# Two graph layers on eight cores: the order of the feature loads, and who does the biases and the small layer-norm operations

### What is the reference?

```python
h = relu(layernorm(x))                      # x: 4096 x 128, adj: 4096 x 4096, f32
inv_deg = 1.0 / (sum(adj, axis=1) + beta)
x = x + inv_deg[:, None] * (adj @ h + beta[:, None] * h) @ kernel + bias

h = relu(layernorm(x))
m = h @ W_msg + b_msg
gates = sigmoid((m @ W_q) @ (m @ W_k).T / sqrt(128) + gate_bias) * adj * adj
u = relu(concatenate([h, gates @ m], axis=1) @ W_upd + b_upd)
x = x + layernorm(u) * gamma + beta_ln
```

### Which lines change?

SyncE loads the second feature group right behind the first, ahead of the kept quad; the other six come in three loads of two groups (512 KB each) after quads 0, 2 and 4 of block 0, where each had been a load of its own after quads 0 (two of them) to 5. The weights come one quad later. GpSimd adds the bias to all eight feature groups in block 1, at units 0, 1, 2, 3, 6, 9, 14 and 15, where it had added one in each block at unit 3. Of the normaliser of a block, ScalarE now adds epsilon to the variances and negates the means, at unit 9; GpSimd does the power and the product, at unit 8 instead of 7. The last block's normalisers, and those of the features and of the output, stay on GpSimd.

```diff
-X_AFTER_QUAD = {0: (1, 2), 1: (3,), 2: (4,), 3: (5,), 4: (6,), 5: (7,)}
-WEIGHTS_AFTER_QUAD = 7
+X_LOADS = ((0,), (1,), (2, 3), (4, 5), (6, 7))
+X_LOAD_AFTER_QUAD = {0: 2, 2: 3, 4: 4}
+WEIGHTS_AFTER_QUAD = 8
...
-POOL_RSTD = 7
-POOL_BIAS = 3
+POOL_RSTD = 8
+ACT_VARIANCE = 9
+POOL_BIAS = (0, 1, 2, 3, 6, 9, 14, 15)
...
-            def load_x(g):
-                sp.dma_start(group_cols(x1, g), group_cols(x, g)).then_inc(x_landed[g], 16)
+            def load_x(n):
+                first = GROUP_START[X_LOADS[n][0]]
+                end = GROUP_START[X_LOADS[n][-1]] + GROUP_SIZE[X_LOADS[n][-1]]
+                sp.dma_start(x1[:, first:end, :], x[:, first:end, :]).then_inc(x_landed[n], 16)
 
             load_x(0)
+            load_x(1)
...
-                for g in X_AFTER_QUAD.get(d, ()):
-                    load_x(g)
+                if d in X_LOAD_AFTER_QUAD:
+                    load_x(X_LOAD_AFTER_QUAD[d])
...
+            def variance(e):
+                act.wait_ge(consts_ready, 4)
+                act.wait_ge(stats_ready, LN_FIRST + e + 1)
+                act.activation(LN_BLOCK[2], LN_BLOCK[1][:, :, 1], ACT.Identity, bias=epsilon[:, 0:1]).then_inc(
+                    block_eps_added, 1)
+                act.activation(LN_BLOCK[4], LN_BLOCK[1][:, :, 0], ACT.Copy, scale=-1.0).then_inc(block_mean_negated, 1)
...
+                if k == ACT_VARIANCE:
+                    variance(e)
...
-                dve.wait_ge(x_landed[g], 16)
+                dve.wait_ge(x_landed[x_load_of(g)], 16)
...
+            def on_pool(n):
+
+                return n - LAST if n >= LN_FIRST + LAST else n
+
             def inv_std(n, ln, shifted):
                 rows_n = ln[2].shape[1]
                 pool.wait_ge(stats_ready, n + 1)
                 pool.tensor_scalar(ln[2], ln[1][:, :, 1], LN_EPS, None, ALU.add).then_inc(eps_added, 1)
                 if shifted:
                     pool.tensor_scalar(ln[4], ln[1][:, :, 0], -1.0, None, ALU.mult).then_inc(mean_negated, 1)
-                pool.wait_ge(eps_added, n + 1)
+                pool.wait_ge(eps_added, on_pool(n) + 1)
                 pool.tensor_tensor(ln[3], ln[2], minus_half[:, 0:rows_n], ALU.pow).then_inc(rstd_ready, 1)
+
+            def shift(n, ln):
+                pool.wait_ge(rstd_ready, n + 1)
+                pool.tensor_tensor(ln[4], ln[4], ln[3], ALU.mult).then_inc(shift_ready, 1)
 
             def normaliser(n, ln):
                 inv_std(n, ln, True)
-                pool.wait_ge(rstd_ready, n + 1)
-                pool.wait_ge(mean_negated, n + 1)
-                pool.tensor_tensor(ln[4], ln[4], ln[3], ALU.mult).then_inc(shift_ready, 1)
+                pool.wait_ge(mean_negated, on_pool(n) + 1)
+                shift(n, ln)
+
+            def block_normaliser(e):
+                pool.wait_ge(block_eps_added, e + 1)
+                pool.tensor_tensor(LN_BLOCK[3], LN_BLOCK[2], minus_half[:, 0:QUAD], ALU.pow).then_inc(rstd_ready, 1)
+                pool.wait_ge(block_mean_negated, e + 1)
+                shift(LN_FIRST + e, LN_BLOCK)
...
-                    if k == POOL_BIAS:
-                        add_bias(b)
+                    if b == 1 and k in POOL_BIAS:
+                        add_bias(POOL_BIAS.index(k))
                     if b > 0 and k == POOL_RSTD:
-                        normaliser(LN_FIRST + b - 1, LN_BLOCK)
+                        block_normaliser(b - 1)
```

More of the change, by code:

```diff
@@ L159, in gnn_kernel @@
         ones = sb("ones", [P, 1])
+        epsilon = sb("epsilon", [P, 1])
         ones_row = sb("ones_row", [1, P])
@@ L183, in gnn_kernel @@
         scr = pb("scr", [P, W])
-        x_landed = [sem(f"x_landed{g}") for g in range(GROUPS)]
+        x_landed = [sem(f"x_landed{n}") for n in range(len(X_LOADS))]
         w_landed = sem("w_landed")
@@ L199, in gnn_kernel @@
         eps_added = sem("eps_added")
+        block_eps_added = sem("block_eps_added")
+        block_mean_negated = sem("block_mean_negated")
         mean_negated = sem("mean_negated")
@@ L351, in group_of, with x_load_of @@
             return max(g for g in range(GROUPS) if GROUP_START[g] <= c)
+        def x_load_of(g):
+            return min(n for n, groups in enumerate(X_LOADS) if g in groups)
         def group_cols(ap, g):
@@ L582, in epilogue @@
                     query()
-            pe.wait_ge(consts_ready, 3)
+            pe.wait_ge(consts_ready, 4)
             pe.wait_ge(ident_ready, 1)
@@ L837, in _ @@
             dve.memset(minus_half[:, :], -0.5).then_inc(consts_ready, 1)
+            dve.memset(epsilon[:, :], LN_EPS).then_inc(consts_ready, 1)
             dve.memset(ones_row[:, :], 1.0).then_inc(consts_ready, 1)
@@ L1028, in _ @@
                                pattern=[[-1, P]], channel_multiplier=1).then_inc(ident_ready, 1)
-            pool.wait_ge(consts_ready, 3)
+            pool.wait_ge(consts_ready, 4)
+            def on_pool(n):
+                return n - LAST if n >= LN_FIRST + LAST else n
             def inv_std(n, ln, shifted):
```

### What did one profiled run look like?

How to read it: one execution, slowest core, us unless ns; L and a number is a source line. 1 busy time by engine, 2 the same in 40 slices (tenths; PEclk the granted TensorE clock), 3 DMA queues, 4 the chain that set the end, 5 groups by cost and what they waited for, 6 DMA issues and landing times.

```text
span 308.7 us, 3863 instructions; the slowest of 8 cores (305.0 to 308.7 us)
## 1 busy us (share of the span) xinstructions
PE 289.4 (94%) x1183; PEld 199.1 (64%) x1183; DVE 256.5 (83%) x374; ACT 186.5 (60%) x279; POOL 236.5 (77%) x163
## 2 busy tenths in 40 slices
PE   7688699999999999999999999999999999999991
PEld 7333246666776558876788668765886578866541
DVE  1478786999999995999799998999999958994734
ACT  3285433566576634976489636866598646944741
POOL 3376682698988498999999999979999999950302
PEclk9999979999999999999999999999999999999997
DMA  7999999789799869999799969999999979940001
GB/s 163 353 251 397 314 336 293 238 311 292 237 289 287 254 208 271 210 351 288 174 313 278 323 261 206 311 324 347 258 181 365 320 201 288 339 174 0 0 0 34
DMA packets 18597, 77.46 MB, mean 251 GB/s; under 512 B 2193, under 2 KB 2449, under 8 KB 15378
## 3 DMA queue, kind: packets, MB, share of 16 engines
q1 hardware_dynamic: 16992, 71.97, 74.4%
q10 hardware_dynamic: 1586, 5.26, 7.1%
HBM read 76.96 MB, written 0.26 MB: 250 GB/s over the span
## 4 chain that ended last, share of the span: by engine, by line
PE 49%; DMA 17%; DVE 15%; POOL 9%; issue 4%; SPq 3%; ACT 2%; POOLq 0%; DVEq 0%
DVE deg_ps L868 9%; DMA adj<-in_adj_t 9%; DMA x<-in_x 8%; PE gate_agg_ps L530 8%; PE agg_ps L426 8%; PE agg_ps L422 7%; PE agg_ps L423 7%; POOL tile_lo L1060 6%; PE agg_ps L439 6%; PE logit_ps L422 1%; PE scr L485 1%; PE logit_ps L426 1%; PE logit_ps L423 1%; PE scr L473 1%; SPq L391 1%
## 5 line engine op out<-in xcount | busy, mean ns | idle before, releaser
L1060 POOL TENSOR_TENSOR tile_lo<-adj,tile_hi 128x1024 fp32r<-128x1024 f32 x69 | 176.3, 2583 | 20.0 <-ACT tile_hi L667 19.6
L868 DVE TENSOR_TENSOR deg_ps<-deg_ps,adj 128x1024 f32<-128x1024 f32 x112 | 137.4, 1226 | 8.6 <-DMA adj<-in_adj_t 1.6
L667 ACT ACTIVATE tile_hi<-adj 128x1024 fp32r<-128x1024 f32 x89 | 92.4, 1054 | 37.0 <-PE agg_ps L426 19.6
L439 PE MATMUL agg_ps<-adj,msg 128*128 128x512 f32 x148 | 69.2, 607 | 6.7 <-DMA adj<-in_adj_t 3.8
L422 PE MATMUL agg_ps<-tile_hi,h_hi 128*128 128x512 f32 x178 | 74.9, 421 | 0.0
L426 PE MATMUL agg_ps<-tile_lo,h_hi 128*128 128x512 f32 x178 | 70.3, 395 | 1.5 <-POOL tile_lo L1060 1.5
L423 PE MATMUL agg_ps<-tile_hi,h_lo 128*128 128x512 f32 x178 | 69.4, 390 | 0.0
L439 PEld LDWEIGHTS agg_ps<-adj,msg 128*128 128x128 f32 x148 | 27.7, 194 | 38.5 <-issue 31.9
L426 PEld LDWEIGHTS agg_ps<-tile_lo,h_hi 128*128 128x128 f32 x178 | 33.4, 188 | 10.9 <-POOL tile_lo L1060 3.7
L423 PEld LDWEIGHTS agg_ps<-tile_hi,h_lo 128*128 128x128 f32 x178 | 33.5, 188 | 8.7 <-issue 2.4
L422 PEld LDWEIGHTS agg_ps<-tile_hi,h_hi 128*128 128x128 f32 x178 | 33.5, 188 | 8.2 <-issue 2.4
(11 more groups left out here) (123 smaller groups left out, 342.4 us busy)
## 6 DMA issues: line engine op xcount, KB each, us to landing
adj<-in_adj_t SPq DMA_DIRECT2D x80, 512.0 KB, 11.9
adj<-in_adj_t SPq DMA_DIRECT2D x25, 1024.0 KB, 10.3
gate_adj<-in_adj_t ACTq DMA_DIRECT2D x10, 512.0 KB, 9.9
x<-in_x SPq DMA_DIRECT2D x8, 256.0 KB, 12.9
gate_adj<-in_adj_t SPq DMA_DIRECT2D x2, 512.0 KB, 7.2
w_sb<-in_weights SPq DMA_DIRECT2D x1, 384.0 KB, 17.8
out<-node_a SPq DMA_DIRECT2D x2, 128.0 KB, 1.8
cols_sb<-in_cols ACTq DMA_DIRECT2D x1, 16.5 KB, 3.7
```

The source lines that it names most:

```text
L439: mm = pe.matmul(dst, msg[:, c, :], adj_unit(b, k)[:, i, :], start=start, stop=stop)
L667: act.activation(tile_hi[:, tile_slot(unit), :, :], adj_unit(b, k), ACT.Copy).then_inc(hi_ready, 1)
L868: dve.tensor_tensor(deg_ps[:, :, :], deg_ps[:, :, :], here, ALU.add).then_inc(deg_added, 1)
L1060: pool.tensor_tensor(tile_lo[:, s, :, :], adj_unit(b, k), tile_hi[:, s, :, :].bitcast(F32), ALU.subtract).then_inc(lo_pool_ready, 1)
```

### How long did it take before?

| what | before |
|---|---|
| time, median of 2 runs | 310.26 us (310.05 to 310.46) |
| the profiled execution: its time, span of its slowest core | 310.93 us, 308.7 us |
| spans of the eight cores | 305.0 to 308.7 us |
| busy share: TensorE, VectorE, ScalarE, GpSimd | 94%, 83%, 60%, 77% |
| TensorE busy in 0 to 50 us, 50 to 290 us | 40.4, 237.3 us |
| DMA share in 10 to 50 us | 0.95 to 1.02 |
| granted TensorE clock in 30 to 40, 40 to 50 us, and from 50 to 290 us | 0.95, 0.88, 1.00 |
| TensorE's idle time for GpSimd's `tile_lo`; for the gates (VectorE) | 1.5 us in 2 waits; 0.9 us in 1 wait |

### What was predicted before the run?

The queue of loads bounds the head, TensorE the kernel from 60 us on. Head 0, blocks 1.8 us and a few tenths of the gate wait make 2.3 us gained: 308.0 us, range 305.2 to 310.4.

### What happened to the run time?

Change in run time: -0.89%.

The kernel went from 311.32 us (median of 11 runs, 310.05 to 313.24) to 308.69 us (median of 12). The ratio is 0.9911, with a 95% interval of 0.9884 to 0.9938. The profiled execution took 310.5 us.

A forecast was written before the change was run, and what follows sets the result against it.

The forecast's parts named there:

- Blocks 5 and 6 lose 1.8 us to GpSimd: Two later blocks take 68.3 us, 1.8 over undisturbed; taking 2.9 us off GpSimd in each should remove the 1.8.
- A few tenths of the wait for the gates in block 2: At 100 us, a few tenths of TensorE's 0.9 us wait for the gates should go.
- The biases fall into block 1, where GpSimd has room: Block 1: seven added biases, some 15 us, stand beside only six differences (15.5 us); four can run while GpSimd waits.
- The first wait of the head: Head, at 17 us: 2.92 us wait for ScalarE's second feature group shrinks 1 to 2 us, waited again at 38; net 0.
- The way to the other side: ScalarE stops at unit 9, delaying each block's rounded tiles by some tenths; with a later kept quad (0.8 us), 312 us.

The follow-up runs named there:

- the pairing: Kernel before with feature groups 2-3, 4-5 and 6-7 loaded in pairs after quads 0, 2 and 4, second group and weights unmoved; ratio 0.9968.
- its place alone: Kernel before with GpSimd's whole normaliser, epsilon and negation included, at unit 8 instead of 7; ratio 1.0026.

### Why the time came out so

The forecast was 308.0 us, 2.3 us gained; measured were 308.69 us and 2.6 us between the medians. Time and direction were right, the place of the gain was not.

Below, the second and third projection are TensorE's of blocks 1 and 2, which it does at the start of blocks 2 and 3; their starts are means over the eight cores. The kernel before and the kernel after were profiled on two chips, the first one and one called C; the kernels with parts of the change ran on chips A, B and C. By the third projection the kernel after was ahead by 2.1 us on the first chip and 2.0 on C. A ± is a 95% interval over the runs.

**The main cause.** GpSimd's normaliser of block 0 stood ahead of the `tile_lo` of unit 8 in block 1. Taking this stop away is the largest single effect that a run isolates: with only the normaliser changed (two of its operations on ScalarE, the rest behind unit 8) the mean span of the cores fell by 2.1 ± 0.4 us, of 2.6 ± 0.6 for the whole change. GpSimd's instructions follow one another in the trace as the program has them: it stood still for VectorE's statistics, did four small operations, and only then began the difference that TensorE needed. Core 1 of the kernel before, chip C, timeline of GpSimd and then of TensorE (start, length, instructions, idle before):

```profile
60.15 0.23 POOL L1033 TENSOR_SCALAR ve_sb<-mean_var_sb 128x4 f32<-128x4 f32 x1 [1.73 <-DVE mean_var_sb L847]
60.46 0.23 POOL L1035 TENSOR_SCALAR ve_sb<-mean_var_sb 128x4 f32<-128x4 f32 x1
60.65 1.04 POOL L1037 TENSOR_TENSOR ve_sb<-ve_sb,minus_half 128x4 f32<-128x4 f32 x1
61.77 0.20 POOL L1043 TENSOR_TENSOR ve_sb<-ve_sb 128x4 f32<-128x4 f32 x1
61.92 4.69 POOL L1060 TENSOR_TENSOR tile_lo<-adj,tile_hi 128x1024 fp32r<-128x1024 f32 x2
```

```profile
64.32 0.51 PE L426 MATMUL agg_ps<-tile_lo,h_hi 128*128 128x512 f32 x1 [2.81 <-POOL tile_lo L1060]
64.66 0.41 PE L422 MATMUL agg_ps<-tile_hi,h_hi 128*128 128x512 f32 x1
64.89 0.61 PE L423 MATMUL agg_ps<-tile_hi,h_lo 128*128 128x512 f32 x1
65.30 0.63 PE L426 MATMUL agg_ps<-tile_lo,h_hi 128*128 128x512 f32 x1
```

The same stop stands in all eight cores of that profile, at 2.4 to 2.9 us. The last two lines show its second price: the products are 0.61 and 0.63 us long and start 0.41 us apart, where ahead of the stop they had been 0.39 to 0.40 long and 0.23 apart. Stretches of that core (TensorE busy, its weight loads, VectorE, ScalarE, GpSimd, granted clock, DMA share, GB/s):

```profile
60.00:66.00 6.00, 3.19 (x13) 2.35 (x12) 5.69 (x6) 5.68 (x10) 5.69 (x6) 0.91 0.93 266
66.00:72.00 6.00, 6.00 (x21) 3.70 (x21) 5.79 (x6) 1.55 (x2) 6.00 (x3) 0.81 0.67 225
```

Behind the stop the clock was granted at the lower of its two levels, 1.2 instead of 2.4 GHz, for a while: (1 - 0.91) x 6 + (1 - 0.81) x 6 = 1.7 us of work are missing. The Trainium skill ("TensorE: Matmul & The Clock Gate", section "What's actually happening") names these two states of the clock, set by how busy the engine has been of late; the trace agrees, as the products start 0.23 us apart ahead of the fall and 0.41 us behind it. Counted over the eleven profiles by each core's own longest wait in block 1, the cores in which the granted clock fell between 60 and 72 us:

| longest wait of the core | kernels whose cores these are | cores with the fall |
|---|---|---|
| 2.1 to 2.9 us, for GpSimd | before (all cores on chip C, four on the first), and those that leave the normaliser as it was: all new loads, the second group ahead, the pairing, the biases | 33 of 44 |
| 1.3 to 1.8 us, for VectorE or GpSimd | after (both chips), all but the loads, and two cores of the kernel before on the first chip | 10 of 26 |
| up to 0.9 us | the normaliser's part alone, its place alone, and two cores of the kernel before on the first chip | 0 of 18 |

The runs bear this out. The span times what the mean granted clock lacks to 1.00 fell from 5.1 to 3.2 us with the normaliser's part alone: by this estimate 1.9 of the 2.1 us that this part won. It fell from 5.2 to 3.7 us on chip C, both with the place alone and with the whole change.

With the small operations on ScalarE and the rest of the normaliser behind unit 8 the kernel took 0.9916 of the time before; the whole change took 0.9911 on the first chip and 0.9881 on chip C. The place frees block 1 (the second projection starts at 82.4 us instead of 84.9), and the two operations taken off GpSimd keep the later blocks from paying for the place. With the place alone the ratio was 1.0026, and the four blocks from 3 to 6 took 136.6 us instead of 133.9 with both. The operations on ScalarE without the new place were not run, so it is not shown that they need it.

This part does not add up with the others to the whole. With the biases in block 1 beside it, and the loads in the old order, the kernel took 0.9947 (mean span -1.1 ± 0.4 us): the biases took back about half. With the new loads alone it took 0.9986 (-0.3 ± 0.6 us). The whole change won 2.6 ± 0.6, more than these two together by 1.2 us, with an uncertainty of 0.9. Nor does the first chip's pair of profiles show a gain where the stop stands: from the first to the third projection both kernels took the same (68.4 and 68.3 us), and 2.0 of the 2.1 us stood ahead of the first projection. In that profile of the kernel before, the stop was small in some cores (0 to 2.8 us, 1.9 in the mean, against 2.8 on chip C) and the clock fell in two. How much of the 2.6 us measured on the first chip comes from the stop is therefore not shown.

**Point by point.**

*Blocks 5 and 6 lose 1.8 us to GpSimd, and its relief of 2.9 us a block brings that back.* This is the step that failed. The mechanism is real: with the biases gone from the later blocks TensorE's waits for GpSimd vanished there (after, chip C: none in any core from 120 us on; one of 0.7 us in one core with the engines' new work and the old loads). Its size was wrong. The loss of 1.8 us was that of the slowest core; of the other seven, three had 0.9 to 2.6 us and four had none, and the mean was 0.8. In the mean of eight, the four blocks from 3 to 6 went from 133.6 to 133.2 us on one chip and from 134.0 to 133.6 on the other: 0.4 us, not 1.8. What was followed of the loss that is left is late adjacency. From the chain that ended last, core 4 of the kernel with the new work of the engines and the old loads:

```profile
182.17 16.12 DMA adj<-in_adj_t
...
198.31 0.02 ACT tile_hi L671
...
199.28 1.01 ACT node_a L704 x3
...
200.97 1.12 PE agg_ps L484 x4
```

A load took 16 us to land, ScalarE's relu stood behind the tile that it carried, and TensorE's transposes behind the relu. That block took 37.0 us, and no relief of GpSimd mends it. Moving the biases alone, with the normaliser left as it was, brought 0.9966 (mean span -0.8 ± 0.4 us).

*A few tenths of the wait for the gates in block 2.* This wait was 0.9 us on five of eight cores before, on chip C on two, and none of the sixteen cores has it there after. It is a debt to VectorE: where block 1 was short all cores paid it, 0.6 us with the normaliser's part alone (block 1 32.8 us) and 0.9 to 1.0 with its place alone (33.0 us); where TensorE had waited longer for VectorE in block 1 nobody did.

*The biases fall into block 1, where GpSimd has room.* This failed in part. The room was there, but not for VectorE. Core 5 of the kernel after, chip C, timeline of GpSimd and of VectorE:

```profile
63.05 1.27 POOL L1087 TENSOR_TENSOR x<-x,rows_sb 128x512 f32<-128x512 f32 x1
64.28 8.04 POOL L1094 TENSOR_TENSOR tile_lo<-adj,tile_hi 128x1024 fp32r<-128x1024 f32 x3
```

```profile
64.88 2.85 DVE L903 TENSOR_TENSOR tile_lo<-adj,tile_hi 128x1024 fp32r<-128x1024 f32 x1
```

and VectorE's same instruction in core 4 of the kernel with the normaliser's part alone, where the first of GpSimd's two differences had begun 1.9 us before it:

```profile
61.71 5.71 POOL L1087 TENSOR_TENSOR tile_lo<-adj,tile_hi 128x1024 fp32r<-128x1024 f32 x2 [0.88 <-ACT tile_hi L671]
```

```profile
63.62 1.54 DVE L896 TENSOR_TENSOR tile_lo<-adj,tile_hi 128x1024 fp32r<-128x1024 f32 x1
```

The bias at unit 9 pushes GpSimd's next difference onto VectorE's of unit 10, which then takes 2.86 us in the mean of the cores instead of 1.46, and TensorE waits 1.3 to 1.8 us for it instead of 0.6 to 0.9. The cleanest pair differs in the biases alone, both with the old loads: block 1 took 32.8 us without them in it and 34.7 with them, block 2 35.2 and 34.3. Half of what TensorE waits more for VectorE in block 1 it waits less in block 2; the third projection starts at 117.4 and 119.1 us, and in mean span the gain is 2.1 us without and 1.1 with them. These two ran on chips B and A. The whole change, with its new loads, is at 34.0, 34.3 and 117.6 us. The Trainium skill ("SBUF — State Buffer", section "Who interferes with whom") says that a VectorE instruction with two inputs in SBUF contends with a GpSimd instruction that reads SBUF. The trace agrees: this one has both inputs there and stretches, while VectorE's degree additions, with one input in PSUM, stay at 1.2 us in all these kernels.

*The first wait of the head shrinks by 1 to 2 us, but the head brings nothing, as the queue of loads is full and the same bytes are ahead.* The first half was right: TensorE's idle time between 12 and 20 us fell from 2.8 to 1.8 us on the first chip and from 3.3 to 1.9 on C, in the mean of the cores. The second half was right for the second group ahead of the kept quad (alone 0.9998). Not quite for the pairing: it brings VectorE's last statistics half a microsecond to one forward, which shows at the second projection as 0.5 us with the pairing alone and 1.0 with all of the new loads. The pairing alone took 0.9968 (mean span -0.9 ± 0.5 us); all the loads alone are at 0.9986, which cannot be told from nothing. And on the first chip 2.0 us of the whole change's gain stood ahead of the first projection, where the forecast counted 0.

*What was missed.* The stop at unit 8 in block 1. In the core that the page shows it was 0.8 us, one of the smallest; in six other cores of the same profile it was 1.3 to 2.8. TensorE's timeline in that core 2 and in core 0:

```profile
64.06 0.51 PE L426 MATMUL agg_ps<-tile_lo,h_hi 128*128 128x512 f32 x1 [0.77 <-POOL tile_lo L1060]
```

```profile
62.44 0.80 PE L426 MATMUL agg_ps<-tile_lo,h_hi 128*128 128x512 f32 x1 [2.84 <-POOL tile_lo L1060]
```

The forecast took the waits of the slowest core for those of all. That its total came out right is luck: it counted 1.8 us in the later blocks where 0.4 were, and a few tenths for all that lies before 120 us, where 2 were. The metric is that of the slowest core: in the runs on chip C its span fell by 3.2 us, the mean of the cores by 2.6.

*The way to the other side,* ScalarE standing at unit 9 for the statistics, did occur, but small: ScalarE waited 1.4 us in all seven blocks together in core 6 of the kernel with the normaliser's part alone, and TensorE's transposes in block 1 at most 0.4.

**Left open.** With the loads alone blocks 3 to 6 took 1.2 us more than in the kernel before; this was seen in one profile and not isolated. The loads brought 0.1% alone, but the whole change (0.9881, chip C) and the change without them (0.9947, chip A) are 0.7% apart: whether the loads are worth more beside the new work of the engines is not settled. Three kernels were not run: the whole change with the biases left one in each block, the whole change without the biases at units 6 and 9 of block 1, and ScalarE's two operations with the normaliser still at unit 7.

### What carries over to other kernels?

On an engine that works in order, look at what a waiting instruction holds up behind it, not only at its own cost: a normaliser that stood ahead of one more tile cost TensorE 2.8 us, and its lower clock behind that up to 3.4. When such an instruction is moved, make it shorter as well if the engine has no slack elsewhere: here the place won 2.5 us in one block and lost up to 0.8 in each later one, until 0.6 us of work left the engine too. Read a wait in all cores before sizing it; the slowest core of one execution may show the smallest or the largest. And try the parts together as well as alone: the biases won 0.8 us of mean span alone and cost about 1 beside the normaliser's new form.

### What did the runs show of the hardware?

- The granted clock of TensorE fell in 33 of 44 cores that had a single wait of 2.1 to 2.9 us, although the engine was busy before and behind it, in 10 of 26 with 1.3 to 1.8 us, and in none of 18 whose waits there stayed at or below 0.9 us. The loss was 1.7 us in most of the 33, and 3.4 us in six of them (0.71 and 0.72 in two stretches of 6 us in the kernel before, core 0, chip C).
- A difference of 128x1024 f32 from SBUF on VectorE took 1.5 us or 2.9 us, depending on when GpSimd began one of its own; the additions with an input in PSUM took 1.2 us beside the same neighbours.
- Two operations of 0.23 us each on 128x4 values cost GpSimd 0.6 us (1.85 us between two differences with them, 1.28 without), as there is a gap of up to 0.1 us around each.
